# The first convolution's tables loaded narrow and widened by ScalarE, with a reordered start and end

## The diff under test

- The tables are no longer stored four times shifted in device memory. ScalarE loads 32 partitions of a pair of channels from band1_d (32 x 704 float32) into one of five buffers, copies them one shift further to partitions 32 to 63 (widen_w1), and these 64 to partitions 64 to 127 (double_w1). Loads, copies, matmuls and evictions go by pairs of channels instead of groups of four.
- At the start, the memsets of X and L are gone or moved, the band of the first convolution waits for its own pad alone, the zeros in device memory come from another tile in 12 smaller stores, and the projection of the first sample waits for the pads instead of the zeros.
- At the end, f1 of sample 14 goes between the groups of the second convolution of sample 15, f1 of sample 15 goes into the turn of its own f2 (AFTER_LAST), and the last turn falls away. f1 of samples 13 to 15 uses buffers in X instead of RA.
- M1, M2 and M2a share a tile with two of the table buffers.

```diff
-        w1t = [RE[:, 2880 + 1024 * q:2880 + 1024 * q + 1024].rearrange("p (c z) -> p c z", c=G) for q in range(2)]
+        MM = sb("MM", [128, 1464])
+        w1t = [t.rearrange("p (c z) -> p c z", c=2) for t in [RE[:, 2880 + 704 * j:2880 + 704 * j + 704] for j in range(3)]
+               + [MM[:, 704 * j:704 * j + 704] for j in range(2)]]
...
-            def load_w1(g, v1):
-                act.dma_start(w1t[g % 2].rearrange("p c z -> p (c z)"),
-                              w1_d[v1, :, G * g:G * g + G, :].rearrange("p c z -> p (c z)")).then_inc(w1_loaded[g % 2], 16)
+            def load_w1(pair, v1):
+
+                act.dma_start(w1t[pair % W1B][0:32, :, :].rearrange("p c z -> p (c z)"),
+                              band1_d[:, v1, 2 * pair:2 * pair + 2, :].rearrange("p c z -> p (c z)")).then_inc(w1_loaded[pair % W1B], 16)
+
+            def widen_w1(s, pair):
+
+                t = w1t[pair % W1B]
+                wait_alone(act, w1_loaded[pair % W1B], w1_count(s, pair))
+                nc.scalar.activation(t[32:64, :, 32:352], t[0:32, :, 0:320], ACT.Identity).then_inc(w1_steps, 1)
+
+            def double_w1(s, pair):
+
+                t = w1t[pair % W1B]
+                wait_alone(act, w1_steps, 32 * s + pair + 1)
+                nc.scalar.activation(t[64:128, :, 96:352], t[0:64, :, 32:288], ACT.Identity).then_inc(w1_ready, 1)
...
                 for g in range(NG):
                     if t.new:
-                        evac_conv1(s, g)
-                        if g < NG - 2:
-                            load_w1(g + 2, v1)
+                        for pair in (2 * g, 2 * g + 1):
+                            wait_alone(act, conv1_mm, s * 32 + pair + 1)
+                            if pair + W1B < 32:
+                                load_w1(pair + W1B, v1)
+                            if pair + 2 < 32:
+                                widen_w1(s, pair + 2)
+                            evac_conv1(s, pair)
+                            if pair + 2 < 32:
+                                double_w1(s, pair + 2)
...
+            def conv1(s, pair):
+                wait_alone(pe, w1_ready, 32 * s + pair + 1)
+                wait_alone(pe, conv1_evac, s * 32 + pair - 1)
+                w = w1t[pair % W1B]
+                for ch in range(2):
+                    c = 2 * pair + ch
+                    o = psA[pair % 2][:, ch * N1:(ch + 1) * N1].rearrange("p (b t) -> p b t", t=TO1)
+                    rhs = X[:, :, 0:T1, c:c + 1].rearrange("p b t c -> p b (t c)")
+                    nc.tensor.matmul(o[:, :, 0:T1], w[:, ch, 96:224], rhs, start=True, stop=False, skip_group_check=True)
+                    ins = nc.tensor.matmul(o[:, :, 1:1 + T1], w[:, ch, 224:352], rhs, start=False, stop=True,
+                                           skip_group_check=True)
+                ins.then_inc(conv1_mm, 1)
...
-            sp.wait_ge(s_pad_d, 16 * 7)
-            expand(band1_d, pad1_d, RIN1, 2 * C2 * J1, 32)
-            expand(bandsp_d, padsp_d, 48, 28, 64)
-            sp.wait_ge(s_band, 32)
-            for v in range(2):
-                for k in range(Q1):
-                    sp.dma_start(w1_d[v, 32 * k:32 * k + 32, :, :], band1_d[:, v, :, (3 - k) * 32:(3 - k) * 32 + WB1]).then_inc(s_w1, 16)
-            sp.wait_ge(s_memset, 1)
...
+            sp.wait_ge(pad1_stored, 16)
+            expand(band1_d, pad1_d, RIN1, 2 * C2 * J1, 32, s_band1)
+            sp.wait_ge(pads_stored, 16 * 5)
+            expand(bandsp_d, padsp_d, 48, 28, 64, s_band)
...
-            nc.gpsimd.memset(X[:, :, :, :].rearrange("p b t c -> p (b t c)"), 0.0)
-            nc.gpsimd.memset(L[:, :], 1.0).then_inc(ident_zero, 1)
-            pool.wait_ge(ident_zero, 1)
...
                 if isinstance(s, int) and s == 0:
-                    act.wait_ge(s_zeroed, 16 * 6)
+                    act.wait_ge(pads_stored, 16 * 5)
...
-            for s in range(B - 1, B + 3):
+            for s in range(B - 1, B + 2):
...
+                    if t.also:
+
+                        wait_alone(pe, f2_add, 45 * (m + 1))
+                        for g in range(NG):
+                            conv2(k, g, g % 2, g // 2)
+                            finish1(n + 1, g)
+                    else:
+                        repeat(pe, 0, 8, groups, t.first)
```

More of the change, by code:

```diff
@@ L56 @@
 SPB = 40
+W1B = 5
 MEAN_STEPS, ROUTE_STEPS = 17, 30
@@ L64 @@
          11: (("f1", 11),), 12: (("f1", 12), ("f1", 13)), 13: (("f1", 14),), 14: (("f1", 15),), 15: ()}
+AFTER_LAST = {0: (("gt", 0), ("f1", 0), ("f2", 0)), 1: (("f1", 1), ("f1", 2), ("f2", 1)), 2: (("f1", 3), ("f1", 4), ("f2", 2)),
+              3: (("f1", 5), ("f1", 6), ("f2", 3)), 4: (("f1", 7), ("f1", 8), ("f2", 4))}
+AFTER_LAST.update({g: (("f1", g + 4),) for g in range(5, 12)})
+AFTER_LAST.update({g: () for g in range(12, 16)})
 def conv_block(nc, x, proj_w, w1, b1, w2, b2, att1_w, att1_b, att2_w, att2_b, sp_w, sp_b, out):
@@ L191, in conv_block @@
         bias_loaded = sem("bias_loaded")
-        w1_loaded = [sem(f"w1_loaded{i}") for i in range(2)]
+        w1_loaded = [sem(f"w1_loaded{i}") for i in range(W1B)]
+        w1_steps = sem("w1_steps")
+        w1_ready = sem("w1_ready")
         conv1_mm = sem("conv1_mm")
@@ L236, in conv_block @@
         XA = (6, 5, 5)
+        NZ = 12
         ST1, SST, LND, MP2 = 16 * 24, 16 * 18, 16 * 24, 16 * 12
@@ L268, in __init__ @@
                 self.two = not fixed or 2 <= s <= B + 1
-                self.one = not fixed or 3 <= s <= B + 2
+                self.one = not fixed or 3 <= s <= B + 1
+                if fixed and s == B + 1:
+                    self.n = B - 1
+                self.also = fixed and s == B
+                self.after = AFTER_LAST if fixed and s == B + 1 else AFTER
                 self.conv2 = not fixed or 1 <= s <= B
@@ L293, in wait_x, with w1_count, late @@
             eng.wait_ge(x_loaded[b % 2], 16 * (3 * s + b // 2 + 1))
+        def w1_count(s, pair):
+            return 16 * ((7 if pair % W1B < 2 else 6) * s + pair // W1B + 1)
+        def late(n):
+            return 1 if isinstance(n, int) and n >= B - 3 else 0
         def xa_count(n, u):
@@ L455, in turn @@
                     load_xf(m, 1)
+                    if not t.new and not t.conv2:
+                        load_g1(m)
                     if t.conv2:
@@ L474, in turn @@
                     store_att1(s)
-                if t.two:
+                if t.two and (t.new or t.conv2):
                     load_g1(m)
@@ L543, in _, with zero, set_ones @@
             load_x(0, 1)
-            pool.dma_start(strip_d.rearrange("a b c d -> (a b c d)").rearrange("(p n) -> p n", p=128), Xf[:, 0:14580]).then_inc(s_zeroed, 16)
-            for md in (map1_d, map2_d):
[L546 to L554, removed]
+            def zero(dst, parts, times, n):
+                pool.dma_start(dst, view(minc[0:parts, :, :], 0, [[0, times], [1, n]])).then_inc(s_zeroed, 16)
+            sd = strip_d.tensor
+            for half in range(2):
+                zero(bass.AP(sd, 480 * half, [[1920, 54], [BK * 54 * 1920, 3], [1, 480]]), 54, 3, 480)
+            zero(bass.AP(sd, 5 * 54 * 1920 + 1600, [[1920, 54], [BK * 54 * 1920, 3], [1, 320]]), 54, 3, 320)
+            for p in range(1, 3):
+                zero(bass.AP(sd, ((p * BK + 1) * 54 + 53) * 1920, [[54 * 1920, 4], [480, 4], [1, 480]]), 4, 4, 480)
+            zero(bass.AP(sd, (BK * 54 + 53) * 1920 + 960, [[BK * 54 * 1920, 2], [480, 2], [1, 480]]), 2, 2, 480)
+            zero(bass.AP(sd, ((BK + 5) * 54 + 53) * 1920, [[BK * 54 * 1920, 2], [400, 4], [1, 400]]), 2, 4, 400)
+            for md in (map1_d, map2_d):
+                zero(bass.AP(md.tensor, 0, [[168 * W, 2 * B], [240, 2], [1, 240]]), 2 * B, 2, 240)
+                zero(bass.AP(md.tensor, 163 * W, [[168 * W, 2 * B], [400, 2], [1, 400]]), 2 * B, 2, 400)
+            zero(bass.AP(gate_d.tensor, 160 * W, [[168 * W, B], [640, 2], [1, 640]]), B, 2, 640)
+            def set_ones():
+                pool.wait_ge(tab2_stored, 16)
+                nc.gpsimd.memset(L[:, :], 1.0).then_inc(s_ones, 1)
+                pool.wait_ge(s_ones, 1)
             def double_w2(k, h, j):
@@ L598, in finish1, with piece1 @@
                     load_xa(n, u)
[L599 to L605, removed]
+            def piece1(n, u):
+                if u < NU1 - 2:
+                    wait_alone(pool, pr_ready, 16 * n + u + 1)
+                    load_at(n, u + 2)
+                    wait_alone(pool, out1_stored[(u + 2) % 3], xa_count(n, u + 2) - 32)
+                    load_xa(n, u + 2)
+                store_xa(n, u)
             def turn(t):
-                s, k = t.s, t.k
+                s, n, k = t.s, t.n, t.k
                 if t.new:
@@ L613, in turn @@
                         load_x(s, b)
+                if isinstance(s, int) and s == 0:
+                    set_ones()
                 if t.one:
-                    finish1(t)
+                    begin1(t, n)
+                    for u in range(NU1):
```

(55 more changed lines are left out.)

120 lines of the change are left out of this document (57 added, 63 removed).

## What the kernel has to compute

```python
def _route(x, att_w, att_b, conv_ws, conv_bs, dilation):
    pooled = x.mean(axis=(2, 3))
    idx = jnp.argmax(jax.nn.softmax(pooled @ att_w.T + att_b, axis=1), axis=1)
    outs = jnp.stack([_dwconv(x, w, b, dilation) for w, b in zip(conv_ws, conv_bs)], axis=1)
    return jnp.take_along_axis(outs, idx[:, None, None, None, None], axis=1)[:, 0]

x_proj = jnp.einsum('bchw,oc->bohw', x, proj_w)             # 128 -> 64 channels
att1 = _route(x_proj, att1_w, att1_b, [w3, w5], [b3, b5], 1)     # depthwise 3x3 or 5x5
att2 = _route(att1, att2_w, att2_b, [w7, w9, w11], [...], 3)     # depthwise, dilation 3
out = jnp.concatenate([att1, att2], axis=1)
att = jnp.concatenate([out.mean(axis=1, keepdims=True), out.max(axis=1, keepdims=True)], axis=1)
att = jax.nn.sigmoid(conv7x7(att, sp_w) + sp_b)
return out * (att[:, 0:1] + att[:, 1:2]) + x
```

## Baseline

| | before |
|---|---|
| median of 3 runs | 6509.45 us (6501.57 to 6514.16) |
| profiled execution | 6496.81 us, its span 6495.1 us |
| TensorE matmul / weight load busy | 75% / 51% |
| VectorE / ScalarE / GpSimd busy | 48% / 33% / 20% |
| moved by DMA | 1396.05 MB, mean 215 GB/s |
| mean granted TensorE clock | 0.844 |

### Its profile

How to read it: one execution, slowest core, us unless ns; L and a number is a source line. 1 busy time by engine, 2 the same in 40 slices (tenths; PEclk the granted TensorE clock), 3 DMA queues, 4 the chain that set the end, 5 groups by cost and what they waited for, 6 DMA issues and landing times.

```text
span 6495.1 us, 160891 instructions
## 1 busy us (share of the span) xinstructions
PE 4863.1 (75%) x62816; PEld 3336.9 (51%) x62816; DVE 3131.1 (48%) x3835; ACT 2138.7 (33%) x4354; POOL 1279.7 (20%) x2006
## 2 busy tenths in 40 slices
PE   3659888787878788787878878787787878785542
PEld 1326465465646455464745546474554647464442
DVE  2042636454554654465454445545454554645263
ACT  2224334251424324142433415243341524331210
POOL 3001011211212121221212121121212112121214
PEclk9879899897989889798988979898897988886665
DMA  8885586969789696968869696887959688795657
GB/s 214 255 236 170 163 208 195 259 190 257 208 230 249 182 253 182 255 205 237 238 192 251 182 257 205 233 232 200 250 182 252 205 231 232 199 241 154 174 145 194
DMA packets 1044178, 1396.05 MB, mean 215 GB/s; under 512 B 666476, under 2 KB 877805, under 8 KB 1012701
## 3 DMA queue, kind: packets, MB, share of 16 engines
q1 hardware_dynamic: 872012, 595.02, 38.2%
q0 software_dynamic: 90416, 561.75, 27.3%
q10 hardware_dynamic: 81314, 234.18, 12.3%
HBM read 1055.02 MB, written 480.03 MB: 236 GB/s over the span
## 4 chain that ended last, share of the span: by engine, by line
DMA 37%; PE 34%; DVE 10%; issue 8%; SPq 5%; POOL 3%; ACT 1%; ACTq 1%; POOLq 0%; DVEq 0%; another core or an unknown queue 0%
DMA out_dram<-RX 18%; PE psC L913 12%; DMA RX<-w_d 8%; DMA RX<-in_x_dram 8%; PE psA L851 5%; PE psA L852 5%; DVE M2a L1118 5%; PE psA L786 4%; PE psB L882 2%; PE psB L795 2%; DVE M L1118 2%; PE psB L861 2%; DMA RX<-nat_d 2%; SPq L415 1%; PE psB L892 1%
## 5 line engine op out<-in xcount | busy, mean ns | idle before, releaser
L913 PE MATMUL psC<-RX 61*60 61x120 f32 (+7 forms) x49152 | 1447.0, 265 | 209.8 <-POOL RX L559 76.5
L913 PEld LDWEIGHTS psC<-RX 61*60 61x60 f32 x49152 | 1384.6, 132 | 280.3 <-issue 277.5
L683 ACT ACTIVATE X<-psA,bias 128x246 f32<-128x246 f32 x1024 | 639.8, 739 | 2340.7 <-PE psA L852 2340.7
L851 PE MATMUL psA<-X,RX 128*128 128x240 f32 x2048 | 1027.4, 591 | 247.1 <-DMA RX<-w_d 246.6
L852 PE MATMUL psA<-X,RX 128*128 128x240 f32 x2048 | 1013.0, 583 | 0.0
L786 PE MATMUL psA<-RX,projt 128*64 128x512 f32 x1920 | 570.1, 678 | 234.9 <-DMA RX<-in_x_dram 194.8
L851 PEld LDWEIGHTS psA<-X,RX 128*128 128x128 f32 x2048 | 471.0, 241 | 529.3 <-issue 337.2
L882 PE MATMUL psB<-ident,L 124*128 124x124 f32 x2160 | 434.8, 348 | 389.2 <-DVE RX L1192 334.6
L1206 DVE TENSOR_TENSOR RX<-RX,G 80x1280 f32<-80x1280 f32 x256 | 378.5, 1483 | 691.9 <-DMA RX<-nat_d 684.0
L1118 DVE TENSOR_REDUCE M2a<-L 124x135 f32<-124x6480 f32 x64 | 394.1, 6220 | 652.1 <-ACT L L713 652.1
L559 POOL COPY RX<-RX 64x720 f32<-64x720 f32 x512 | 398.1, 782 | 1477.3 <-DMA RX<-w_d 1476.6
(11 more groups left out here) (106 smaller groups left out, 3481.5 us busy)
## 6 DMA issues: line engine op xcount, KB each, us to landing
RX<-in_x_dram POOLq DMA_DIRECT2D x64, 2560.0 KB, 11.0
RX<-w_d ACTq DMA_DIRECT2D x256, 512.0 KB, 8.6
RX<-nat_d POOLq DMA_DIRECT2D x256, 400.0 KB, 7.8
RX<-in_x_dram POOLq DMA_DIRECT2D x512, 200.0 KB, 6.2
out_dram<-RX POOLq DMA_DIRECT2D x512, 200.0 KB, 6.0
RX<-w_d ACTq DMA_DIRECT2D x512, 180.0 KB
RX<-in_x_dram SPq DMA_DIRECT2D x128, 720.0 KB, 11.9
out_dram<-RX SPq DMA_DIRECT2D x128, 720.0 KB, 14.3
```

The source lines that it names most:

```text
L683: ins = nc.scalar.activation(X[:, :, :, c:c + 1].rearrange("p b t c -> p (b t c)"), psA[p][:, ch * N1:(ch + 1) * N1], ACT.Identity, bias=b ...
L851: nc.tensor.matmul(o[:, :, 0:T1], w1t[g % 2][:, cc, 0:128], rhs, start=True, stop=False, skip_group_check=True)
L913: ins = nc.tensor.matmul(o[:, :, 0:kk, a:b], w2t[2 * q + p][rows, ch, z:z + PB], src[rows, 2 * p + ch, 0:nf, 3 * cg + dc:3 * cg + dc + kk, ...
```

## On the chip

New time over old: 0.9737, so faster.

The changed kernel takes 6342.56 us in the median of 4 runs (6326.84 to 6353.46), against 6511.81 us before: a ratio of 0.9737 with a 95% interval of 0.9708 to 0.9766, 2.6% faster, 169 us. The forecast was 6270 us and 240 us. All executions of this document were in the chip's fast state but one, of the kernel with the copies shrunk (7282 us at a granted clock of 0.547), which is left out of its median.

The account below looks back on a forecast made before the run. Transfers were taken to bound the first stretch of each turn, about 125 us, and TensorE the second. From 6509 us, less 105 (steady turns), 65 (start) and 70 (end), it predicted about 6270 us, range 6150 to 6390.

Parts of the forecast that it names:

- 105 us in the steady turns: Steady turns: 2.4 MB less table load in the full stretch, 8 us a turn at 295 GB/s, over 13 turns.
- 65 us at the start: Start: 65 us off without the widened-table copy and two large memsets, and with the projection no longer behind the zeros.
- 70 us at the end: End: last turn of about 115 us goes, piece moved into last second convolution costs about 45 us; 70 us net.
- The step on which bytes count: Steady turn: only 7 of 16 groups, about 2.4 of 5.4 MB, fall in the transfer-bound first stretch; TensorE bounds the second.
- ScalarE's copies fit: First convolution: copies 1.35 us, with two evictions 2.8 us a pair, against TensorE's 4.2 us in the late stretch.
- The strongest way to the other side: Issue and waits bring ScalarE to 5.2 us on all 512 pairs, costing about 510 us: some 6780 us; slower 0.05.

Follow-up runs that it names:

- four traces: Traces of the changed kernel and of it with only table copies (6383.37 us), projection start (6362.07 us) or end (6364.69 us) put back.

## Looking back

### Why the forecast had the direction and the place right, and 70 us too much

The change loads the first convolution's tables narrow and lets ScalarE widen them, and it shortens the start and the end. It took the kernel from 6511.8 to 6342.6 us, 169 us less. The forecast was 6270 us, 240 less, as the sum of 105 us in the steady turns, 65 us at the start and 70 us at the end. By the traces they gave 65, 66 and 33 us.

In a steady turn one sample's first convolution runs first beside the final stages of both halves of older samples ("first stretch"; f1 is the final stage of a sample's first 64 channels, f2 that of the other 64), and then beside f1 alone ("late stretch").

**Main cause: the table bytes, and at the start the eight table copies.** With loads of 264 KB a pair of channels instead of 88 KB put back into the changed kernel, all else kept but two copies at the start that this needs, each steady turn grew by 14.1 us, and the whole took 6519.9 us against 6501.7 us for the kernel before: 1.0026 (1.0010 to 1.0043). So without the smaller loads nothing is gained, though the start and the end keep most of what they gave; a steady turn is then 8.7 us longer than before. The kernel before moved 256 KB a pair, 168 more than 88; in proportion that is 14.1 x 168 / 176, an estimate of 13.5 us a turn for the bytes alone. The mean busy time of the 16 DMA engines on the table packets, summed over the trace's packets, went from 29.0 us a turn before to 11.1 after, and to 31.4 with the bytes put back. At the start the eight copies in device memory are the largest part: with them alone put back turn 3 began 59 us later.

The Trainium skill, "DMA: Bandwidth & Descriptors", section "Issuing engines are not separate DMA queues", says that transfers from all issuing engines run on the same 16 DMA engines. The traces fit that: with the table bytes that ScalarE issues put back, VectorE's waits for f1's loads, which GpSimd issues, went from 466.7 to 586.5 us over twelve turns, and GpSimd's waits for its stores from 962.9 to 1228.5 us, while TensorE's waits for the tables themselves hardly changed (77.2 and 82.5 us).

**The step on which bytes count was too narrow.** The forecast counted the 2.4 MB less in the first stretch alone (about 125 us by its count, 108.6 by the matmuls), 8 us a turn, and took the late stretch as bound by TensorE. The late stretch is paced by transfers as well: with the bytes put back it took 83.9 us instead of 77.8, the first one 111.5 instead of 103.8. In the late stretch of one steady turn of the changed kernel (3363 to 3442 us; total us, times, longest) VectorE waits for the f1 loads and GpSimd's issues for the f1 stores, while ScalarE still waits for TensorE:

```profile
DVE RX L1288 <- DMA RX<-nat_d: 41.7, 7, 11.9
POOL RX L609 <- DMA out_dram<-RX: 37.2, 7, 11.6
ACT RX L734 <- PE psA L923: 22.5, 6, 11.6
```

**What gave most of it back.** A steady turn got 5.4 us shorter, not 8 as forecast and not 13.5, and 65 us came of the twelve steady turns where 105 were forecast for thirteen. With the copies shrunk to a column, a turn takes 2.4 us less (4.0 against the changed kernel's own trace), 1.5 of it before the first pair, which waits for load, first copy and second copy in a row. Another part shows in the DMA engines: the table packets took 18 us less of their time in a turn, but all packets together only 12.8 us less (303.8 before, 291.0 in the mean of four traces). The other transfers, but for some small ones the same in number and size, took longer; 2 us of that are f2's loads and stores of 11520 bytes a packet (41.0 and 43.1 us a turn). With the bytes put back it was 311.0 us, 20 us more for 14.1 us of a turn. In that proportion 12.8 us are worth 9 us a turn, and less 2.4 for the copies that leaves an estimate of 6.6 us, near the 5.4 measured. Why the other transfers took longer stays open: the work by pairs instead of groups of four and the larger number of waits were not taken apart by any run. So it is in part luck that 8 us a turn came near the measured 5.4: the bytes were put too low, and what the rebuilding cost was put at nothing.

**"ScalarE's copies fit" nearly held for steady turns, and failed for the first two.** The forecast set 2.8 us a pair on ScalarE against 4.2 us on TensorE. The copies cost what it said, 735 and 628 ns. But 4.2 us was read where other pieces run in between. In turns 0 and 1 nothing does, TensorE takes 3.3 us a pair, and it waits 0.5 us before every second pair: these first convolutions went from 107 to 115 us. With the copies shrunk from the second sample on, so that the widening is left out, the kernel took 6282.4 us, 60 us less. The strongest way to the other side, a chain of 5.2 us on every pair, did not come.

**The start came out as forecast, in part by luck.** The 65 us had no sum behind them. The first convolution of the first sample started at 130 us instead of 222, 92 us earlier; the first three turns, slower than before, gave 26 back, 16 of them in the first convolutions of turns 0 and 1, so that turn 3 begins 66 us earlier. The largest part is the eight copies of the widened tables in device memory: with these alone put back the first convolution started at 181 us and turn 3 began 59 us later. The other 41 us up to 222 go with the narrow tables, which are built sooner (the copies could begin at 118 us instead of 158); no run put that back alone. The earlier projection is needed as well: with the two memsets ahead and the projection behind the zeros and the last pad, the first convolution started at 163 us, 17 us after the projection, and turn 3 began 30 us later. The parts do not add up, since they run side by side.

**The end was sized wrongly.** The forecast subtracted the whole last turn, 115 us, and added 45 us to the last second convolution. That convolution grew by 32 us, from 90.6 to 122.2, less than forecast. What was left out is an order: f1 of the last sample now runs in the turn that computes this sample's gate, and can't start before it. It started 88 us after the last second convolution, where f1 of the sample before had started 48 us after it. From that start of f1 to the end of the kernel it took 146 us instead of 247, 101 less: what is gone there is the turn of f1 alone. The turn before reached the last second convolution 5 us sooner, and 101 - 32 - 41 + 5 is 33 us by the traces. With the end put back the kernel took 22 us more in the runs' medians and 29 us more in its trace.

### What to carry to other kernels

Where the DMA engines are full, sum up the transfers of all stretches that wait for one of them, not only of those with TensorE idle: a stretch with a busy TensorE may still be paced by loads between the matmuls. When a stage is moved into another, look for what its first instruction depends on in the new place; a turn that falls away gives back what the moved work has to wait for. When bytes are put back for a test, look at how many packets are in flight before the time is believed, and read the result by stretch: a total that comes back to the old time need not mean that the bytes were all of the gain.

### What the runs showed of the hardware

The number of rows of a load decided how many of its packets were in flight at a time. In steady turns the loads of 32, 96 and 128 rows had at most 15, 17 and 17 packets in flight for over 99% of the time that any was; the load of 92 rows had at most 4, and one of 3 times 32 rows at most 3, for 98% of it. At about the same bytes the kernel took 6519.9 us with 96 plain rows, 7187.8 us with 92 and 7701.4 us with 3 x 32.

The Trainium skill, "DMA: Bandwidth & Descriptors", section "Why a DMA increments its semaphore by 16 and not by 1", says that a DMA is split over the largest number of engines, up to 16, that divides the slowest dimension of both its patterns. The traces agree: 92 = 4 x 23 gave 4 packets in flight, an outer dimension of 3 gave 3, and 96 gave up to 17.

The issue of loads slowed too, but not by the row count alone. With 3 x 32 rows the median issue of a table load went from 0.33 to 0.73 us and the mean to 1.45 us; with 92 rows the median was 0.26 us and with 96 rows 0.33. SyncE's loads of L took 2.9 us to issue in the mean in the changed kernel, 3.4 with 96 rows, 4.0 with 92 and 4.5 with 3 x 32. Why was not tried.
